# A fused attention and window-transformer kernel: Gelus from SBUF in one instruction, the norm's chain on GpSimd, maxima turned at full width, the quads' inverses in one instruction

## What was changed

- Window branch, MLP: each of the six gate blocks is copied from PSUM to SBUF with its bias (`keep_gates`, Identity), four and then two through the same bank `ps[1]`. One Gelu then runs in place over five blocks (128x640) and one over the last (42 rows). The up halves are computed when the gates have been copied, and gated in two groups. `hT` and the hidden tile move into the tile of the scores. Slots are given out anew.
- Layer norm: the variance and its `+ EPS` stay on DVE; the inverse root (guess and three rounds, 13 instructions) and the mean's product go to POOL (`norm_factors`). The clamp of the squared norms goes to POOL as well.
- Attention: `invert_quads` is one instruction of 512 columns, whose second operand reads the two halves in reverse order. The tile of the maxima's parts is 128 columns wide, the matmul that turns it writes 128 rows, and the copy takes 128 rows instead of 2.

```diff
-    "mp": [sb(f"top_parts{i}", [P, 2], BF16) for i in range(2)],
+    "mp": [sb(f"top_parts{i}", [P, P], BF16) for i in range(2)],
...
-    pe.matmul(out[0:2, 0:P], t["mp"][n % 2][:, :], t["ident16"][:, :], start=True, stop=True)
+    pe.matmul(out[:, 0:P], t["mp"][n % 2][:, :], t["ident16"][:, :], start=True, stop=True)
...
-    act.activation(t["mrow"][n % 2][0:2, :], bank(("M", n))[0:2, 0:P], ACT.Copy)
+    act.activation(t["mrow"][n % 2][:, :], bank(("M", n))[:, 0:P], ACT.Copy)
...
     def invert_quads(k):
-        for c in range(2):
-            other = p4[k % 3][:, (1 - c) * Q8:(2 - c) * Q8]
-            dve.tensor_tensor(inv[(k + 1) % 2][:, c * Q8:(c + 1) * Q8], inv[k % 2][:, 0:Q8], other,
-                              ALU.mult).then_inc(s["quad_inv"], 1)
+        other = p4[k % 3][:, :].rearrange("p (c n) -> p c n", c=2)[:, ::-1, :]
+        dve.tensor_tensor(inv[(k + 1) % 2][:, :].rearrange("p (c n) -> p c n", c=2),
+                          inv[k % 2][:, 0:Q8].unsqueeze(1).broadcast_to([P, 2, Q8]), other,
+                          ALU.mult).then_inc(s["quad_inv"], 1)
...
-PE_H_TURN, PE_GATES, PE_EARLY, PE_LATE, PE_DOWN = 5, (8, 10), (12, 13), (16, 18), (21, 22)
-ACT_XT, ACT_K, ACT_Q, ACT_V, ACT_QT, ACT_KT = 1, 5, 7, 9, 21, 25
-ACT_EXPS, ACT_ST, ACT_OT, ACT_NORM, ACT_HT, ACT_GELU = ((32, 33), (40, 41)), (43, 47), 57, 3, 6, 14
-DVE_STATS, DVE_GATE_EARLY, DVE_GATE_LATE, DVE_X2 = 2, 20, 21, 26
+PE_SHIFT, PE_H_TURN, PE_GATES, PE_LAST_GATES, PE_UP, PE_LAST_UP, PE_DOWN = 1, 9, (11, 12), 14, 16, 20, (21, 24)
+ACT_XT, ACT_K, ACT_Q, ACT_V, ACT_QT, ACT_KT = 1, 5, 9, 18, 24, 26
+ACT_NORM, ACT_HT, ACT_GATES, ACT_LAST_GATES, ACT_GELU = 7, 10, 13, 15, 16
+DVE_STATS, DVE_GATE, DVE_LAST_GATE, DVE_X2 = 4, 20, 22, 27
+POOL_FACTORS = 5
...
+    def keep_gates(j, q0, q1):
+        if q0 == 0:
+            act.wait_ge(s["gates"], j + 1)
+            if j:
+                act.wait_ge(s["down"], j)
+        else:
+            act.wait_ge(s["last_gates"], j + 1)
+        for q in range(q0, q1):
+            mc = FC[q][1]
+            act.activation(f["hh"][q][0:mc, :], ps[1][0:mc, (q - q0) * P:(q - q0 + 1) * P], ACT.Identity,
+                           bias=f["b1"][0:mc, 1, q:q + 1]).then_inc(s["gates_kept"], 1)
+
     def gelu(j):
-        act.wait_ge(s["gates"], j + 1)
-        if j:
-            act.wait_ge(s["down"], j)
-        for q, (c0, mc) in enumerate(FC):
-            src = ps[1][0:mc, q * P:(q + 1) * P] if q < PER else ps[0][0:mc, (q - PER) * P:(q - PER + 1) * P]
-            act.activation(f["hh"][0:mc, q, :], src, ACT.Gelu, bias=f["b1"][0:mc, 1, q:q + 1]).then_inc(s["gelu"], 1)
+        act.wait_ge(s["gates_kept"], NFC * (j + 1))
+        act.activation(f["full"][:, 0:FULL * P], f["full"][:, 0:FULL * P], ACT.Gelu).then_inc(s["gelu"], 1)
+        act.activation(f["last"][0:REST, :], f["last"][0:REST, :], ACT.Gelu).then_inc(s["gelu"], 1)
...
     def stats(j):
...
-        dve.tensor_scalar(f["mv"][:, 1:2], f["mv"][:, 1:2], EPS, -0.5, ALU.add, ALU.mult).then_inc(s["ln_rstd"], 1)
-        newton(dve, f["lr"][:, :], f["mv"][:, 1:2], f["lt"][:, :], s["ln_rstd"], ROOT_OPS * j + 1)
-        dve.wait_ge(s["ln_rstd"], ROOT_OPS * (j + 1))
-        dve.scalar_tensor_tensor(out=f["lm"][:, :], in0=f["mv"][:, 0:1], scalar=-1.0, in1=f["lr"][:, :],
-                                 op0=ALU.mult, op1=ALU.mult).then_inc(s["ln_mean"], 1)
+        dve.tensor_scalar(f["mv"][:, 1:2], f["mv"][:, 1:2], EPS, None, ALU.add).then_inc(s["ln_var"], 1)
...
+    def norm_factors(j):
+        pool.wait_ge(s["ln_var"], j + 1)
+        if j:
+            pool.wait_ge(s["normed"], j)
+        rsqrt_guess(pool, f["lr"][:, :], f["mv"][:, 1:2], s["ln_rstd"], RSQRT_OPS * j)
+        rsqrt_rounds(pool, f["lr"][:, :], f["mv"][:, 1:2], f["lt"][:, :], s["ln_rstd"], RSQRT_OPS * j, range(3))
+        pool.wait_ge(s["ln_rstd"], RSQRT_OPS * (j + 1))
+        pool.tensor_scalar(f["lm"][:, :], f["mv"][:, 0:1], -1.0, f["lr"][:, :], ALU.mult,
+                           ALU.mult).then_inc(s["ln_mean"], 1)
...
     def squares(i):
...
-        dve.tensor_scalar(f["ssq"][:, :], f["ssq"][:, :], 1e-24, None, ALU.max).then_inc(s["sq_sums"], 1)
...
     def norms(i, step):
...
+            pool.tensor_scalar(f["ssq"][:, :], f["ssq"][:, :], 1e-24, None, ALU.max).then_inc(s["ssq"], 1)
```

More of the change, by code:

```diff
@@ L709, in copy_row @@
     def copy_row(n):
-        act.activation(t["mrow"][n % 2][0:2, :], bank(("M", n))[0:2, 0:P], ACT.Copy).then_inc(s["emptied"], 1)
+        act.activation(t["mrow"][n % 2][:, :], bank(("M", n))[:, 0:P], ACT.Copy).then_inc(s["emptied"], 1)
     def exponentials(n, g):
@@ L791, in split_top @@
         dve.wait_ge(s["top"], 4 * n + 4)
+        if n == 0:
+            dve.wait_ge(s["consts_set"], 1)
         if n >= 2:
@@ L855, in pool_attend @@
     pool.memset(t["pole"][:, :], POLE * SHRINK)
-    for row in t["mrow"]:
-        pool.memset(row[:, :], 0.0)
+    for parts in t["mp"]:
+        pool.memset(parts[:, :], 0.0)
     pool.memset(t["minus"][:, :], 0.0).then_inc(s["consts_set"], 1)
@@ L917, in ffn_tensors @@
          "st": sb("ln_stats", [P, 2, 6]), "mv": sb("ln_mv", [P, 2]), "lr": sb("ln_rstd", [P, 1]),
-         "lm": sb("ln_mean", [P, 1]), "hn": sb("hn", [P, D]), "hT": sb("hT", [P, DC, P]),
-         "hh": sb("hidden", [P, NFC, P]), "x2": [sb(f"x2_{i}", [P, D]) for i in range(2)],
+         "lm": sb("ln_mean", [P, 1]), "hn": sb("hn", [P, D]), "last": sb("hidden_last", [P, P]), "x2": [sb(f"x2_{i}", [P, D]) for i in range(2)],
          "ps": [ctx.enter_context(nc.psum_tensor(f"second_ps{i}", [P, G], F32)) for i in range(2)]}
@@ L923, in ffn_tensors @@
     f["qk"], f["tmp"], f["sT"] = sh[:, 0:2, :], sh[:, 2:4, :], [sh[:, i, :] for i in range(4)]
+    f["hT"], f["full"] = f["s"][:, 0, :].rearrange("p (c n) -> p c n", n=P), f["s"][:, 1:4, :].rearrange("p a n -> p (a n)")
+    f["hh"] = [f["full"][:, q * P:(q + 1) * P] for q in range(FULL)] + [f["last"][:, :]]
     f["o"], f["oT"] = sh[:, 0, :], sh[:, 1, :].rearrange("p (c n) -> p c n", n=P)
@@ L928 @@
 FFN_SEMS = """w_qkv w_wo w_mlp x_in0 x_in1 stored0 stored1
[L929 to L932, removed]
+    x_turned q_dot k_dot v_dot qk_turned sims s_turned weighed o_turned proj shifted h_turned gates last_gates up last_up down
+    xT qk_squared v_copied qk_T exps s_T o_T normed h_T gates_kept gelu
+    sq_sums ssq rinv tops neg_top rs_inv o_scaled x1 ln_stats ln_agg ln_var ln_rstd ln_mean gated x2
+    consts_set seam roped q_rot k_rot"""
 CONSTS_SET = 8
+Q_STEPS, K_STEPS = 3, 4
 def window(i):
@@ L1076, in q_turn @@
         if i:
-            pe.wait_ge(s["gated"], NFC * (i - 1) + NFC - PER)
-        pe.wait_ge(s["q_rot"], i + 1)
+            pe.wait_ge(s["gated"], NFC * i)
+        pe.wait_ge(s["q_rot"], Q_STEPS * (i + 1))
         turn(0)
@@ L1082, in k_turn @@
         pe.wait_ge(s["qk_T"], 2 * i + 1)
-        pe.wait_ge(s["k_rot"], i + 1)
+        pe.wait_ge(s["k_rot"], K_STEPS * (i + 1))
         turn(1)
@@ L1146, in out_proj, with shift @@
         mm.then_inc(s["proj"], 1)
[L1148 to L1152, removed]
+    def shift(j):
+        w = window(j)[1]
+        pe.wait_ge(s["x1"], j + 1)
+        mm = pe.matmul(ps[1][:, 0:P], f["down1"][:, :], f["x1"][j % 2][:, P:D], start=True, stop=(w == 0))
         if w:
-            mm = pe.matmul(ps[1][:, 0:P], f["corner"][:, :], f["x1"][(i + 1) % 2][:, P:D], start=False, stop=True)
+            mm = pe.matmul(ps[1][:, 0:P], f["corner"][:, :], f["x1"][(j + 1) % 2][:, P:D], start=False, stop=True)
         mm.then_inc(s["shifted"], 1)
@@ L1177, in gates, with last_gates, all_up, last_up @@
         for q in (2 * half, 2 * half + 1):
-            up(ps[1], q, 1, q)
-    def early(j, part):
-        if part and j + 1 < NWIN:
+            mm = up(ps[1], q, 1, q)
+        if half:
+            mm.then_inc(s["gates"], 1)
+    def last_gates(j):
+        pe.wait_ge(s["gates_kept"], NFC * j + PER)
+        for q in range(PER, NFC):
+            mm = up(ps[1], q - PER, 1, q)
+        mm.then_inc(s["last_gates"], 1)
+    def all_up(j):
+        pe.wait_ge(s["gates_kept"], NFC * (j + 1))
+        for q in range(PER):
+            mm = up(ps[1], q, 0, q)
+        mm.then_inc(s["up"], 1)
+    def last_up(j):
+        if j + 1 < NWIN:
             pe.wait_ge(s["v_copied"], j + 2)
         for q in range(PER, NFC):
[L1185 to L1195, removed]
+            mm = up(ps[0], q - PER, 0, q)
+        mm.then_inc(s["last_up"], 1)
     def down(j, half):
-        if half == 0:
-            pe.wait_ge(s["gated"], NFC * (j + 1))
+        pe.wait_ge(s["gated"], NFC * j + (NFC if half else PER))
         for c in range(half * NFC // 2, (half + 1) * NFC // 2):
             rows = FC[c][1] + (c == NFC - 1)
-            mm = pe.matmul(ps[1][:, 0:D], f["hh"][0:rows, c, :], f["w2"][0:rows, c, :],
+            mm = pe.matmul(ps[1][:, 0:D], f["hh"][c][0:rows, :], f["w2"][0:rows, c, :],
                            start=(c == 0), stop=(c == NFC - 1))
@@ L1232, in pe_ffn @@
```

(73 more changed lines are left out.)

18 lines of the change are left out of this document (9 added, 9 removed).

## The program it belongs to

```python
xn = layernorm(x)
out = x + attention(xn) + window_branch(xn)

# attention: 16 heads of 16; q, k, v from _yat_dense
attn = einsum('bqhd,bkhd->bhqk', q, k)
sq = attn * attn
w = softmax(sq / (nsum - 2.0 * sq + EPS))
out = einsum('bhqk,bkhd->bqhd', w, v) @ wo + bo

# window_branch: 2 layers on 2 x 2048 tokens, 8 heads of 64, windows of 128
q = l2norm(q) * q_scale;  k = l2norm(k) * k_scale;  q, k = rotary_xpos(q, k)
x = x + local_attention(q, k, v) @ wo
h = shift_token(x)
h = (h - mean(h)) / sqrt(var(h) + 1e-5) * lg + lb
a, g = split(h @ w1 + b1, 2)             # 2 x 682 columns
x = x + (a * gelu(g)) @ w2 + b2
```

## The kernel as it stood

| | before |
|---|---|
| time, median of three runs | 8752.94 us (8745.92 to 8760.66) |
| profiled execution: its own time / span | 8792.55 us / 8790.8 us |
| busy, share of the span | PE 88%, DVE 90%, ACT 75%, POOL 80% |
| mean granted clock of TensorE | 0.949 of full speed |
| from 4000 to 4500 us: DVE's first guess (L87), mean (L1421), clamp (L1371), mean ns of one, once per window each | 154, 636, 854 |
| from 4000 to 4500 us: ACT's Gelus (L1326), mean ns of one, six per window | 371 |
| from 4000 to 4500 us: ACT's wait for the mean (L1305), four windows | 16.6 us |

### One profiled run, no edit

How to read it: one execution, slowest core, us unless ns; L and a number is a source line. 1 busy time by engine, 2 the same in 40 slices (tenths; PEclk the granted TensorE clock), 3 DMA queues, 4 the chain that set the end, 5 groups by cost and what they waited for, 6 DMA issues and landing times.

```text
span 8790.8 us, 190984 instructions
## 1 busy us (share of the span) xinstructions
PE 7742.5 (88%) x70400; PEld 5049.2 (57%) x70400; DVE 7896.9 (90%) x12807; ACT 6636.0 (75%) x13687; POOL 6995.4 (80%) x5886
## 2 busy tenths in 40 slices
PE   5588989999998898899898889889988988999898
PEld 3245555565555555555555556555555655555555
DVE  7589999999998998999899999989999999999996
ACT  3377777777787787787777778878877777877775
POOL 4388888888788888888878878878888888888785
PEclk7689999999999999999999999999999999999999
DMA  3600000000000000000000000000000000000002
GB/s 87 164 25 6 16 6 15 7 6 15 7 14 7 15 7 6 15 7 14 7 16 25 6 15 7 14 7 6 14 7 15 7 14 6 7 14 7 8 6 82
DMA packets 311177, 160.69 MB, mean 18 GB/s; under 512 B 219534, under 2 KB 305124, under 8 KB 308196
## 3 DMA queue, kind: packets, MB, share of 16 engines
q1 hardware_dynamic: 310244, 148.46, 6.1%
HBM read 85.48 MB, written 62.91 MB: 17 GB/s over the span
## 4 chain that ended last, share of the span: by engine, by line
PE 36%; DVE 34%; issue 17%; ACT 10%; POOL 2%; DMA 0%; DVEq 0%; SPq 0%; ACTq 0%; POOLq 0%
DVE weights L785 13%; PE rotating_ps L645 9%; DVE inverse_ps L775 8%; PE out_ps L660 5%; PE second_ps L1166 5%; PE rotating_ps L631 4%; PE rotating_ps L649 4%; PE second_ps L1049 3%; DVE inverse_ps L766 3%; ACT weights_T L716 2%; PE second_ps L1203 2%; ACT weights L699 2%; DVE f_ln_tmp L94 2%; DVE f_ln_tmp L92 1%; DVE f_ln_rstd L96 1%
## 5 line engine op out<-in xcount | busy, mean ns | idle before, releaser
L716 ACT ACTIVATE weights_T<-rotating_ps 128x512 f32<-128x512 f32 x4096 | 2454.7, 599 | 1310.6 <-PE rotating_ps L649 1282.7
L847 POOL TENSOR_TENSOR pair<-weights 128x1024 f32<-128x1024 f32 x1024 | 2420.7, 2364 | 1000.2 <-ACT weights L707 369.4
L699 ACT ACTIVATE weights<-rotating_ps,score_unit 128x512 f32<-128x512 f32 x4096 | 2827.7, 691 | 37.1 <-PE rotating_ps L631 37.0
L645 PE MATMUL rotating_ps<-ident,weights 128*128 128x128 f32 x16384 | 2661.6, 286 | 131.3 <-ACT weights_T L716 98.0
L645 PEld LDWEIGHTS rotating_ps<-ident,weights 128*128 128x128 f32 x16384 | 1866.7, 145 | 810.2 <-ACT weights_T L716 312.3
L631 PE MATMUL rotating_ps<-k_stack,q_stack 128*128 128x512 bf16 x4096 | 1607.7, 393 | 563.2 <-ACT weights_T L716 536.8
L758 DVE RECIPROCAL inverse_ps<-oct 128x256 f32<-128x256 f32 x1024 | 1802.5, 1760 | 193.5 <-POOL oct L853 109.9
L785 DVE CUSTOM_DVE_ANT_1 weights<-weights,inverse_ps,row_top 128x1024 f32<-128x1024 f32 x1536 | 1902.4, 1239 | 13.7
L841 POOL TENSOR_SCALAR weights<-weights 128x1536 f32<-128x1536 f32 x1024 | 1512.6, 1477 | 221.8 <-ACT weights L699 143.3
L649 PE MATMUL rotating_ps<-top_row,minus_ones 128*128 128x512 bf16 x4096 | 1576.7, 385 | 0.0
L775 DVE TENSOR_TENSOR inverse_ps<-inverse_ps,pair 128x512 f32<-128x512 f32 x2048 | 1428.2, 697 | 127.4 <-DVE row_top L785 2.7
(11 more groups left out here) (208 smaller groups left out, 8205.9 us busy)
## 6 DMA issues: line engine op xcount, KB each, us to landing
scratch_qstack<-part SPq DMA_DIRECT2D x128, 128.0 KB
scratch_kstack<-part SPq DMA_DIRECT2D x128, 128.0 KB
k_stack<-scratch_kstack SPq DMA_DIRECT2D x16, 1024.0 KB, 5.1
q_stack<-scratch_qstack SPq DMA_DIRECT2D x512, 32.0 KB, 1.8
scratch_values<-values SPq DMA_DIRECT2D x16, 512.0 KB, 7.4
head_values<-scratch_values SPq DMA_DIRECT2D x16, 512.0 KB, 5.9
f_rope_in<-in_rope SPq DMA_DIRECT2D x64, 128.0 KB, 2.2
x_tiles<-in_x SPq DMA_DIRECT2D x8, 512.0 KB, 7.5
```

What stands on the lines that cost most here:

```text
L645: pe.matmul(out[:, j * P:(j + 1) * P], w[n % NW][:, c * P:(c + 1) * P], const["ident"][:, :], start=(j == 0), stop=False, is_transpose=Tru ...
L699: act.activation(w[n % NW][:, j * G:(j + 1) * G], bank(("S", 8 * n + j))[:, :], ACT.Square, scale=keep["unit"][:, tile, h:h + 1]).then_inc ...
L716: act.activation(pt[m % NPT][:, :], bank(("T", m))[:, :], ACT.Exp).then_inc(s["emptied"], 1)
L847: pool.tensor_tensor(pair[:, :], d[:, 0:Q2], d[:, Q2:HALF], ALU.mult).then_inc(s["pairs"], 1)
```

## Expected

DVE was taken to set the pace at about 129 us per window, with POOL becoming the second wall; 9 us less, 120 us per window, over 64 windows gave 576 us off, so 8,180 us, range 8,020 to 8,390.

## Measured

Faster: a run takes 3.6% less time than it did.

| | before | after |
|---|---|---|
| time, median | 8752.44 us (8745.92 to 8760.66, 4 runs) | 8435.16 us (8432.25 to 8442.05, 4 runs) |
| ratio, 95% interval | | 0.9638 (0.9621 to 0.9655) |
| profiled execution: own time / span | 8792.55 / 8790.8 us | 8437.41 / 8435.7 us |

The kernel is 317 us or 3.6% faster, 4.95 us for each of the 64 windows. The forecast was 8,180 us, 9 us per window, in a range that ended at 8,390.

A forecast was written before the change was run, and what follows sets the result against it.

The forecast's parts named there:

- DVE's small dependent instructions for the layer norm: Layer norm's three Newton instructions on DVE: removing them was to save 6.3 us per window, first guess, mean and clamp about 1.6.
- ACT waited for the mean: Layer norm in the window branch: ScalarE's wait for the mean was to go too; no size given.
- The DVE time taken away: Per window: Newton instructions 6.3 us, first guess, mean and clamp about 1.6, quads 1.1; together 9 us.
- DVE runs without a pause between half rows and sets the pace: Middle phase, windows of about 129 us: DVE, busy 92%, was taken as what sets the window's time.
- POOL as a second wall: Per window: fourteen small instructions, 4.3 us, plus the clamp put POOL's floor near 115 us, DVE's falling to about 110.
- DVE's wait before the gate: Window branch's MLP: freeing the bank by copies instead of Gelus was to take most of 2.9 us per window.
- The small terms: ACT gains about 1 us; quads 0.70 us against 0.77; POOL's small instructions 0.2 to 0.26 us, 0.08 between; maxima's width hundredths.

## Afterwards

### Why the forecast had the right direction and the wrong size

**The direction held, and so did its main reason.** The forecast was that DVE's small dependent instructions for the layer norm, slow because they stretch, were the thing to lose. With that chain alone put back on DVE the kernel took 8645.9 us against 8435.2, so its move to POOL is 211 of the 317 us. This is the main cause of the gain. The timeline of the kernel before shows why it was dear (start, us):

```profile
4194.78 1.48 POOL L841 TENSOR_SCALAR weights<-weights 128x1536 f32<-128x1536 f32 x1
...
4194.89 1.38 DVE L94 TENSOR_TENSOR f_ln_tmp<-f_ln_tmp,f_ln_rstd 128x1 f32<-128x1 f32 x1
...
4196.34 2.35 POOL L847 TENSOR_TENSOR pair<-weights 128x1024 f32<-128x1024 f32 x1
...
4196.50 2.21 DVE L92 TENSOR_TENSOR f_ln_tmp<-f_ln_rstd,f_ln_mv 128x1 f32<-128x1 f32 x1
```

An instruction on one element per partition takes 0.16 us when left alone; these took 1.38 and 2.21 us, and ended within 0.02 us of the POOL instruction beside them (4196.27 and 4196.26; 4198.71 and 4198.69). Meanwhile ACT waited for the mean, 217 us from 1000 to 8000 us, and PE and POOL behind it. The forecast named that wait as gained by the move. It is gone, but it isn't part of the 211 us: with the chain back on DVE, ACT did not wait for the mean at all, since the new slots let it take the norm three slots behind the statistics and not one. In that run the held chain made DVE's row maxima late instead, and PE waited 199 us for them. The Trainium skill's page "SBUF — State Buffer", section "SBUF: two separate sides", states such an exclusive lock between the two engines, held for the whole instruction, when a VectorE instruction has two SBUF inputs and GpSimd reads SBUF, or when the VectorE instruction runs in a 2-port mode. By that rule the trace agrees: the instructions held here have both inputs in SBUF.

**The DVE time taken away was sized well.** The forecast was 9 us per window or 576 us. DVE's busy time fell by 490 us, and one instruction that stays, `f_ntop`, grew by 59 us (72.7 to 132.2 us in all). So 549 us were removed.

**The step that failed: "DVE runs without a pause between half rows and sets the pace", so that what DVE loses the window loses (9 us off DVE, 9 us off the window).** In the changed kernel DVE sets the pace in a small part of the window alone. Putting 66 us of DVE work back (the quads in two instructions) cost 12 us. Halving the output projection, in slots where DVE shows no gap, took 58 us from PE and 54 from the kernel. Cutting 209 us from POOL's root gave 115. So PE, POOL and DVE each hold a part of the path, and an engine without gaps was not the bottleneck: DVE was busy without a pause but ahead. With the projection halved its busy time stayed the same, and its waits in other slots fell by 51 us. That the engines follow each other slot by slot as the chain of one window has it is a reading and not shown, and whether DVE set the pace all through in the kernel before was not tried.

**POOL as a second wall was foreseen, but as a floor.** The forecast compared totals, POOL near 115 us and DVE near 110 us plus small gaps, and allowed 120. The window took 123.3 us in the profile, more than either total: POOL has no gap in the MLP slots, where its new fourteen instructions, the clamp, the norms and the rotations all lie, and waits in the late slots, 7.7 us per window (438.6 us before its pairs in 56.75 windows). There it starts its pairs 0.14 us behind the end of ACT's last denominators (4142.74 and 4142.88 us; 4150.68 and 4150.82), so it can't work ahead into its spare time, and work in the crowded slots is not paid for by the room elsewhere. The first of these two pairs of instructions (start, us):

```profile
4142.02 0.72 ACT L707 ACTIVATE weights<-weights,pole 128x512 f32<-128x512 f32 x1
...
4142.88 2.36 POOL L849 TENSOR_TENSOR pair<-weights 128x1024 f32<-128x1024 f32 x1 [1.06 <-issue]
```

DVE's waits ahead of the reciprocals rose from 2.3 to 5.4 us per window, 3.0 of the 3.3 us by which the profiled window's gain of 5.7 us missed the forecast's 9. The rest nearly cancels: `f_ntop` held 1.0 us per window longer and 0.5 us more of waiting for the heads' sums, against 1.1 us less of waiting for gates.

**DVE's wait before the gate was to go (2.9 us per window).** From 3.0 us it fell only to 1.9. It was also of little worth: with Identity for the Gelus that wait fell by another 40 us in all, the wait for octs behind it rose by 37, and the time did not move (8434.9 us).

**The small terms held but one.** ACT was to gain 1 us of work per window; its busy time rose by 15 us in all, 0.2 us per window. One 512-wide instruction took 0.70 us against 0.76 to 0.77 us for the pair, forecast to a hundredth; POOL's new instructions took 0.19 us on one column, 0.27 from start to start, forecast at 0.2 to 0.26 and 0.08; the width of the maxima made no difference (8439.1 us with two rows).

**What stays open.** With the chain on DVE the other parts together are still worth 104 us (8749.5 us before, 8645.9). The width is none of it. The quads are 12 us when put back with the chain on POOL; with the chain on DVE, where DVE has more of the path, they may be more. The rest, up to some 90 us, belongs to the new MLP schedule with its copies and slots, ACT's wait for the mean among it, and to the clamp's move; these were not tried one by one. Why the cut of POOL's root gave 115 us and not 209 is known only as far as POOL then waited 65 us more for its pairs and 22 us more for the squared norms.

### What to carry to other kernels

An engine that shows no gap may still be off the path: before summing its savings, follow the chain through one whole period and note who may hold it in which stretch, and then price each stretch by a run that takes or adds a little work there. Here such runs gave from nothing (ACT's table loads) to nearly all (PE's projection), and the chain's own shares moved by up to 9 points at an equal time. Work moved to another engine should land where that engine waits, not where it is already without a gap, since an engine that waits for its supplier can't work ahead. Small dependent instructions on two SBUF inputs can cost what the GpSimd instruction beside them takes (up to 2.2 us), not what their width suggests (0.16 us).

### What the runs showed of the hardware

- One instruction that stayed on DVE was held up more by its neighbour after the change: `f_ntop` (128x4, both inputs in SBUF) went from 568 to 1033 ns on average. POOL's added work is not the cause: with the chain back on DVE, and POOL busy 81% of the span against 80% before, it took 1043 ns. At 4230.87 us it took 1.80 us and ended at 4232.67, with the POOL pair of 4230.30 us, which took 2.36. ACT's exponentials waited for it 90.2 us between 1000 and 8000 us, against 8.3 before.
- Not only instructions with two SBUF inputs stretched. In the kernel before, the clamp on DVE (128x16, one SBUF input, in place) took from 174 to 2286 ns, 753 on average; the first guess (128x1, one input) took 154 ns on average.
- The VectorE instruction with halves read in reverse and one operand broadcast cost the same as the plain ones of its width: 700 ns against 697 for the 512-wide pairs.
- TensorE's granted clock fell behind the Newton chain. Of the kernel before, two stretches (length, busy times, then the granted clock):

```profile
4198.00:4201.00 3.00, 0.77 (x6) 0.38 (x4) 2.83 (x6) 0.00 (x0) 2.68 (x3) 1.00 0.00 0
...
4204.00:4207.00 3.00, 3.00 (x19) 2.37 (x12) 2.76 (x5) 1.88 (x5) 0.91 (x1) 0.50 0.00 0
```

PE stood idle for 3.9 us while ACT waited, and then ran at half, the 1.2 GHz level: four 512-wide fp32 matmuls took 3.05 us, against 1.88 us at 4196 us with the full clock. The mean over the execution rose from 0.949 to 0.973 with the change. The Trainium skill's page "TensorE: Matmul & The Clock Gate", section "Part 1: The HAM clock gate", states two levels and a gate that follows PE's activity; by that rule, the rows agree.
